# Graph layer, one core: the first subtraction for the parts of y reads PSUM, and the next chunk's products wait for it

**Profiler page.** One profiled execution on the slowest core, in us unless ns is written; L12 is line 12 of the kernel. 1 busy time (PEld: TensorE's weight loads), 2 busy tenths in 40 slices (PEclk: granted clock), 3 DMA queues, 4 the chain that ended last, 5 costly groups with the idle time before them and its releaser, 6 DMA issues.

```text
span 1465.1 us, 49486 instructions
## 1 busy us (share of the span) xinstructions
PE 1344.7 (92%) x14709; PEld 1293.1 (88%) x14709; DVE 1176.8 (80%) x2373; ACT 745.2 (51%) x1479; POOL 831.7 (57%) x833
## 2 busy tenths in 40 slices
PE   1779999999999999999999999999998599999998
PEld 1769998889899899899889998999997599999998
DVE  6878887778787788788778777888886788888885
ACT  3346666666666666667666666767666000000000
POOL 5037777777777777777777777777777100000000
PEclk9979999999999999999999999999998699999999
DMA  9546666666666767666666666666664888888882
GB/s 315 179 133 179 188 180 183 176 179 181 179 188 180 185 177 188 179 181 186 177 181 178 185 182 184 184 187 185 189 182 133 316 304 302 302 301 301 303 303 102
DMA packets 148192, 300.95 MB, mean 205 GB/s; under 512 B 53136, under 2 KB 84476, under 8 KB 138248
## 3 DMA queue, kind: packets, MB, share of 16 engines
q1 hardware_dynamic: 109914, 195.68, 47.0%
q0 software_dynamic: 37632, 103.31, 21.4%
q10 hardware_dynamic: 624, 1.67, 0.5%
HBM read 181.59 MB, written 118.96 MB: 205 GB/s over the span
## 4 chain that ended last, share of the span: by engine, by line
PE 50%; DMA 21%; issue 13%; ACT 6%; POOL 4%; DVE 4%; POOLq 1%; ACTq 1%; DVEq 0%; SPq 0%
PE ps L1220 21%; DMA bins<-stage,to_row 20%; PE ps L1175 14%; PE ps L1155 6%; POOL bins L614 4%; ACT stage L725 4%; PE ps L1157 4%; PE ps L1142 2%; ACT stage L705 1%; DVE shared L796 1%; PE ps L1129 1%; DMA xpart<-in_x_dram 1%; PE ps L1118 0%; PE ps L1113 0%; PE ps L1116 0%
## 5 line engine op out<-in xcount | busy, mean ns | idle before, releaser
L614 POOL DMA_INDIRECT bins<-stage,to_row x784 | 806.4, 1029 | 255.5 <-issue 170.9
L725 ACT CAST stage<-ps 102x585 bf16<-102x585 f32 x784 | 493.6, 656 | 332.5 <-DMA bins<-stage,to_row 232.1
L1175 PE MATMUL ps<-turn_parts,picks 128*102 128x195 bf16 x4704 | 541.4, 256 | 27.8 <-ACT stage L725 15.3
L1175 PEld LDWEIGHTS ps<-turn_parts,picks 128*102 128x102 bf16 x4704 | 430.2, 126 | 49.4 <-issue 35.8
L1155 PE MATMUL ps<-w_attr,stage 128*128 128x128 f32 x1568 | 329.8, 292 | 22.4 <-ACT stage L705 17.8
L915 DVE TENSOR_TENSOR picks<-iota_slot,place 128x612 bf16<-128x612 bf16 x784 | 320.6, 472 | 0.0
L1220 PE MATMUL ps<-shared 128*128 128x192 bf16 x3600 | 306.9, 248 | 3.9 <-DVE shared L975 3.9
L1220 PEld LDWEIGHTS ps<-shared 128*128 128x128 bf16 x3600 | 306.4, 98 | 4.2 <-issue 3.9
L1155 PEld LDWEIGHTS ps<-w_attr,stage 128*128 128x128 f32 x1568 | 237.3, 191 | 36.9 <-issue 35.7
L975 DVE TENSOR_TENSOR shared<-iota_node,keys 128x6144 bf16<-128x6144 bf16 x75 | 249.5, 3354 | 14.2 <-PE ps L1220 14.0
L1157 PE MATMUL ps<-run_in,stage 128*128 128x128 bf16 x2352 | 260.5, 220 | 0.0
(11 more groups left out here) (141 smaller groups left out, 727.9 us busy)
## 6 DMA issues: line engine op xcount, KB each, us to landing
shared<-bins SPq DMA_DIRECT2D x75, 1176.0 KB, 5.4
attr_in<-in_edge_attr_dram SPq DMA_DIRECT2D x195, 256.0 KB
stage<-rel_dram SPq DMA_DIRECT2D x392, 64.0 KB
bins<-stage,to_row POOLq DMA_INDIRECT x784
bins<-picks SPq DMA_DIRECT2D x25, 441.0 KB, 13.6
run_in<-hw_dram SPq DMA_DIRECT2D x392, 23.6 KB
hw_dram<-stage SPq DMA_DIRECT2D x1, 1920.0 KB, 6.0
xpart<-in_x_dram SPq DMA_DIRECT2D x1, 1400.0 KB
```

Of the source, the lines that this page charges most:

```text
L614: nc.gpsimd.indirect_dma_start(out=bins[:, :], out_offset=bass.IndirectOffsetOnAxis(ap=to_row[odd][b][0:SENT, q:q + 1], axis=0), in_=row_o ...
L725: nc.scalar.copy(row_out[b][q][0:ROWS, 0:ROW_USED].rearrange("p (k w) -> p k w", w=PARTS_W), ps_rows[q % 2][0:ROWS, 0:EACH, 0:PARTS_W]).th ...
L1175: last = nc.tensor.matmul(ps_rows[q % 2][0:ROWS, k, 0:PARTS_W], pick[b][0:n, h * 2 + q // 2, k * ROWS:(k + 1) * ROWS, q % 2], upper[b][0:n ...
```

**Starting point.**

| what | value |
|---|---|
| median of 3 runs | 1464.54 us |
| the profiled execution | 1466.97 us, span 1465.1 us |
| PE busy | 1344.7 us (92%) |
| DVE busy | 1176.8 us (80%) |
| ACT busy | 745.2 us (51%) |
| POOL busy | 831.7 us (57%) |
| chain that ended last | PE 50%, DMA 21%, issue 13%, ACT 6%, POOL 4%, DVE 4% |
| L894, DVE, 128x200 from PSUM | 196 times, mean 367 ns |
| L898, DVE, 128x512 | 196 times, mean 689 ns |
| L711, ACT, 128x512 from PSUM | 196 times, mean 590 ns |

**Reference program.**

```python
h = jnp.maximum(_layernorm(x, axis=-1), 0.0)                 # 6250 x 64
gathered = h[dst]                                            # 200000 x 64
concated = jnp.concatenate([gathered, edge_attr_64], axis=-1)
aggregated = jax.ops.segment_sum(concated, src, num_segments=6250)
return x + aggregated @ kernel + bias                        # kernel 128 x 64
```

**Change tried.** The first operand of the first subtraction is read in the PSUM bank of y and no longer in ACT's copy of it. The subtraction's wait for the copy, `y_kept`, stays. PE's products of a chunk wait for the subtraction of the chunk ahead (`rest_ready`) in place of that copy.

```diff
                 vec.wait_ge(y_kept, c + 1)
-                nc.vector.tensor_tensor(parts[b][:, 1, :, 0:F], parts[b][:, 0, :, 0:F], upper[b][:, 0, :, 0:F],
-                                        ALU.subtract).then_inc(rest_ready, 1)
+                nc.vector.tensor_tensor(parts[b][:, 1, :, 0:F], ps_y.rearrange("p q (h f) -> p (q h) f", h=2),
+                                        upper[b][:, 0, :, 0:F], ALU.subtract).then_inc(rest_ready, 1)
...
                     pe.wait_ge(w_landed[b], 32 * (turn + 1))
-                    until(pe, y_kept, c)
+                    until(pe, rest_ready, c)
                     pe.nop(nofuse=True)
```

**After the run.** Run time went down by 3.2%.

The kernel after takes 1415.63 us (median of 6 runs, 1410.34 to 1423.77) against 1464.51 us for the kernel before (6 runs): a ratio of 0.9678, 95% interval 0.9644 to 0.9712. It is 3.2% faster, where 0.4% slower had been forecast. The profiled execution took 1416.43 us.

A forecast was written before the change was run, and what follows sets the result against it. PE, some 5.0 us per 1,024 edges and set back by ACT held by scatters, was taken as the bound. 7 us in late chunks, about a third absorbed, plus 1 us in flowing chunks gave +6 us: 1470.5 us, range 1464 to 1480.

The forecast's parts named there:

- ACT's waits for scatters as disturbances: ACT, held now and then by scatters not landed, copies late and sets PE back; the change takes nothing off this path.
- The added wait as a pure cost: PE's wait for the first subtraction's end only adds time: +6 us in sum.
- 50 late chunks: PE's products, idle for ACT's attribute copy, start 0.14 us later about 50 times: 7 us, about a third absorbed.
- The forecast's own rival: Waits for scatters absorb the delay and shifted scatter issue times thin them: not slower, 1464 us; within 0.3% had 0.36.
- The subtraction kept its length: First subtraction on DVE: expected to stay at 0.69 us with its first operand read from PSUM.
- it still waits for ACT's copy: First subtraction keeps its wait, since its second operand is the upper half of ACT's copy of y.

**Why the prediction was wrong.**

**What bounded the loop.** The forecast took PE, at 5.0 us a chunk of 1,024 edges, as the engine that sets the pace and ACT's waits for scatters as disturbances. In the kernel before it is POOL. Its page line says 57% busy, and its idle time is mostly put down to "issue", but that idle time is a gap of 0.30 us ahead of every scatter that no edit of its waits changed; the longest between 200 and 1060 us is 0.32 us. With it POOL runs back to back: four scatters need 4.98 us, and what they are held behind DVE comes on top. PE is busy for 821.8 of 860 us there, and for 857.8 in the kernel after, where both engines are at their limit. The sum 4 x (mean scatter + 0.305) gives 5.31 us a chunk for the kernel before (measured 5.30), 5.03 for the kernel after (5.03), and 5.72 for the kernel before with 104 rows in each scatter (5.71, at 1545 us). Adding a memset of 0.17 us per chunk on POOL to the kernel after, and nothing else, brought it back from 1415 to 1467 us; the memset itself adds only 0.03 us from scatter to scatter, and the rest is scatters held again. That kernel still had the new wait and the PSUM operand, so the gain is not in these as such but in the scatters that are not held. So what POOL was occupied with, and not a slow landing of packets, was behind the waits of ACT and through it of PE.

**Main cause of the gain.** Scatters are held when they start during a DVE operation with two SBUF operands. In the kernel before a chunk loses 0.33 us to this, in the kernel after 0.05 us. The time for four scatters fell by 0.27 us, which over 196 chunks is 53 us, against 50.5 us between the profiled executions. The new wait of PE brings this about: it keeps the starts of the scatters at moments of the chunk where they are hardly held (169 of 174 chunks, against 28 of 165 before). The wait alone, with both operands in SBUF, took 1411 to 1425 us in five executions of ten and 1441 to 1452 us in the other five. In the trace at 1411 us 169 of 173 chunks have these starts, in the one at 1442 us 89 of 169, so the more of them, the shorter the time.

**What the PSUM operand does.** It ends the holds behind this one subtraction (41 holds, 10.1 us before; none after). By itself it is worth little: read from PSUM, but placed early so that PE seldom waits, the kernel took 1461 us, 0.9972 of before with an interval that holds 1. Holds moved to two other DVE operations, the second subtraction and the comparisons that make PE's one-hot operands. Beside the wait it goes with a steady result: all six executions of the full change lay between 1410 and 1424 us, and so did the eight of two variants that differ from it by one wait of POOL. A scatter that starts in the middle of the first subtraction then costs nothing. That this is why the full change never stayed out of step, that is, away from the favourable starts, is argued and not shown; it rests on the 24 scatters that were held there in the execution of the wait alone at 1442 us.

**The added wait as a pure cost.** The forecast counted 50 late chunks, chunks in which PE's products wait for a copy that ACT makes late, and added 0.14 us to each for the new wait: 7 us, less a third. It took nothing off the path. That is the step that failed: it assumed that the late chunks stay, and with them the scatters' hold on ACT. They were the result of POOL falling behind. With POOL in step ACT waits for scatters for 1.6 us in place of 197 us between 200 and 1060 us, and PE's 43 waits for the late copy are gone, so the 0.14 us are never paid. The forecast's own rival, a shift of the scatters' issue times that thins ACT's waits a little, named the right thing but sized it at next to nothing: 1464 us, where 1415.6 us was measured.

**What held.** The subtraction kept its length (689 to 680 ns) although it reads PSUM; it still waits for ACT's copy; and PE's products do start directly behind it where ACT is not late (its end at 604.31, their weights at 604.38).

**What stays open.** Why the wait keeps the scatters in step, at the starts where they are hardly held. It is not just a slower PE: one more small product on PE left the time at 1465.5 us, 0.9993 of before, and only 25 of 164 chunks in step, though that product may be too small or stand at the wrong place of the chunk. In step, a chunk takes about the same with and without the wait (5.03 and 5.05 us in the traces). The difference is how often the step is lost: 16 times in 28 chunks in the kernel before and 2 in 169 in the kernel after, but 13 in 89 and 2 in 169 in the two traces of the wait alone. What loses it was not isolated.

**What to carry to other kernels.**

Judge an engine by the distance from start to start of its instructions in the loop, not by its busy share: an engine that is 57% busy, with a constant gap before every instruction, was the one that set the pace. Where GpSimd issues indirect DMAs back to back, as here, each VectorE operation with two operands in SBUF can hold one of them, so look at where the starts fall within the loop's period, before and after any change that shifts an engine. Here one changed wait was worth more than the operand that it protects. When times of the same program fall into two groups, run it more often and look at a trace from each.

**What the runs showed of the hardware that was not expected.**

- An indirect scatter of 112 rows takes 0.94 us on POOL, and 0.30 us pass before the next one whether its program has one wait more or one less.
- A scatter of 104 rows takes longer there than one of 112: 0.99 us at least and 1.126 us in the mean, holds included, with the kernel at 1545 us.
- A `tensor_tensor` with both operands in SBUF, float32 or bfloat16, holds a scatter that starts during it until it ends (what is left, less 0.12 us). The same float32 operation with one operand in PSUM holds none: with 0.53 us of it left, the scatter took 0.94 us.
- All 217 held scatters of the kernel before, from 200 to 1080 us, started while such an operation ran; one that started 0.08 us ahead of it took 0.94 us. The lead matters by hundredths of a microsecond: in the kernel with 104 rows 64 scatters that started 0.02 to 0.05 us ahead of a bfloat16 `tensor_tensor` (L887) were held.
- In that kernel a bfloat16 `tensor_scalar` from SBUF to SBUF held 46 scatters too, 0.15 us each with 0.28 us left.
- Behind a memset of 0.17 us the gap ahead of the next scatter is 0.17 us in place of 0.30.
